# Attention layer: the split of the score maxima moved from VectorE to GpSimd, and SyncE's queue reordered

## What was changed

The negative parts of the maxima were made by two operations of VectorE at slot 10 (first half) and after slot 19 (second half). Now GpSimd makes positive parts at slot 12 and at slot 1 of the next step, and ScalarE changes the sign in its copy of the row. VectorE waits for the parts before it overwrites the maxima. In SyncE's queue the store of the reciprocals comes after the copies of the key's parts, the first half's row ahead of the key stack's loads, and the load of the scale behind them. The reciprocals move from slot 8 to slot 13, and GpSimd's multiplication by the scale from slot 16 to slot 1 of the next step, for all batches but the last. In the channel mix, the late transposes use the bank of the key product instead of that of the output.

```diff
--- before.py
+++ after.py
@@ -605,7 +605,7 @@
 
     def bank_at(h):
 
-        return 2 if h < AT_SHARED else BK_OUT
+        return 2 if h < AT_SHARED else BK_K
 
     def vector(dve):
         def step(s, u):
@@ -693,8 +693,6 @@
             if live(s):
                 pe.wait_ge(k_act_ok, s + 1)
                 upto(pe, y_ok, s)
-                if live(f) and f >= AT_SHARED:
-                    pe.wait_ge(aT_ok, f + 1)
                 for t in range(T):
                     last = nc.tensor.matmul(ps[:, BK_OUT, t * D:t * D + D], k_act[:, t * P:t * P + P],
                                             w_v[:, :], start=True, stop=True)
@@ -716,7 +714,7 @@
                                                 start=first, stop=not first)
                 last.then_inc(r_mm, 1)
             if live(h) and h >= AT_SHARED:
-                pe.wait_ge(y_ok, s + 1)
+                pe.wait_ge(relu_ok, f + 1)
                 turn(h)
 
         return step
@@ -953,8 +951,6 @@
                     if live(g):
                         turn(g, 1)
                         lay_out(g, 0, 0, u)
-                    if live(p):
-                        store_rsums(p)
                     if live(s):
                         store_group(s, 0)
                     if live(g):
@@ -968,16 +964,19 @@
                         if live(s):
                             sp.sem_inc(core.tick, 1)
                         load_stacks(g, 0, 0, u)
-                    if live(p):
-                        load_scale(p)
                     if live(s):
                         store_group(s, 1)
                     if live(g):
                         lay_out(g, 1, 1, u)
                         lay_out(g, 1, 2, u)
-                        load_stacks(g, 0, 1, u)
+                    if live(p):
+                        store_rsums(p)
                     if live(m):
                         load_top_row(m, 0, 1 - u)
+                    if live(g):
+                        load_stacks(g, 0, 1, u)
+                    if live(p):
+                        load_scale(p)
                     if live(s):
                         store_group(s, 2)
                     if live(g):
@@ -1001,6 +1000,8 @@
                 def reduce_unit(m, n):
 
                     dve.wait_ge(top_mm, SLOTS * m + n + 1)
+                    if n % (SLOTS // 2) == 0:
+                        upto(dve, parts_ok, 4 * m - 2 + n // (SLOTS // 2) * 2)
                     banks = ps[:, BK_TOP + n % 2 * 2:BK_TOP + n % 2 * 2 + 2, :]
                     (qt, h, _), *more = top_unit_parts(n, 0)[0]
                     if qt == 3:
@@ -1013,18 +1014,6 @@
                                                  banks.rearrange("p i (h c) -> p i h c", h=2), AXX)
                     r.then_inc(top_ok, 1)
 
-                def split_top(m, half):
-
-                    k = 2 * m + half
-                    dve.wait_ge(top_ok, SLOTS * m + SLOTS // 2 * (half + 1))
-                    upto(dve, row_mm, k - 1)
-                    src = top[:, :, half * HH:half * HH + HH]
-                    nc.vector.tensor_scalar(top_parts[:, half, :, 0, :], src, -1.0, None, ALU.mult).then_inc(parts_ok, 1)
-                    dve.wait_ge(parts_ok, 2 * k + 1)
-                    nc.vector.scalar_tensor_tensor(top_parts[:, half, :, 1, :], src, -1.0,
-                                                   top_parts[:, half, :, 0, :], ALU.mult,
-                                                   ALU.subtract).then_inc(parts_ok, 1)
-
                 def rotate_cos(g, w):
 
                     k = 2 * g + w
@@ -1055,10 +1044,8 @@
                                 rotate_cos(g, w)
                             if live(g) and n == slot + 1:
                                 rotate_sin(g, w)
-                        if live(p) and n == 8:
+                        if live(p) and n == 13:
                             invert_sums(p)
-                        if live(m) and n == 10:
-                            split_top(m, 0)
                         if live(done) and n == 11:
                             dve.wait_ge(y_ok, done + 1)
                             take_stats(core, ln_y, lambda t: y[:, t, :])
@@ -1078,8 +1065,6 @@
                             take_stats(core, ln_x, lambda t: x[:, l, t, :], range(2 * (n - 4), 2 * (n - 3)))
                         if live(l) and n == 9:
                             aggregate(core, dve, ln_x, l)
-                    if live(m) and SLOTS - 1 in slots:
-                        split_top(m, 1)
 
                 nc.vector.memset(ones[:, :], 1.0).then_inc(made, 1)
                 mix_step = mix.vector(dve)
@@ -1123,6 +1108,17 @@
                         nc.gpsimd.tensor_tensor(parts[:, 2, :], rest[:, :], parts[:, 1, :],
                                                 ALU.subtract).then_inc(rest_last_ok, 1)
 
+                def split_top(m, half):
+
+                    k = 2 * m + half
+                    pool.wait_ge(top_ok, SLOTS * m + SLOTS // 2 * (half + 1))
+                    upto(pool, row_mm, k - 1)
+                    src = top[:, :, half * HH:half * HH + HH]
+                    nc.gpsimd.tensor_copy(top_parts[:, half, :, 0, :], src).then_inc(parts_ok, 1)
+                    pool.wait_ge(parts_ok, 2 * k + 1)
+                    nc.gpsimd.tensor_tensor(top_parts[:, half, :, 1, :], src, top_parts[:, half, :, 0, :],
+                                            ALU.subtract).then_inc(parts_ok, 1)
+
                 def keep_causal(s, n):
 
                     j = n % 5
@@ -1143,11 +1139,17 @@
                     nc.gpsimd.tensor_tensor(o_T[:, :], heads[:, :], scale[:, :], ALU.mult).then_inc(o_T_ok, 1)
 
                 def step(s, u, slots=range(SLOTS)):
-                    l, g, p, done = s + 3, s + 2, s - 1, s - 2
+                    l, g, m, p, done = s + 3, s + 2, s + 1, s - 1, s - 2
                     for n in slots:
                         if live(s):
                             keep_causal(s, n)
-                        if live(p) and n == 16:
+                        if live(s) and n == 1:
+                            split_top(s, 1)
+                        if live(m) and n == 12:
+                            split_top(m, 0)
+                        if live(done) and done < B - 1 and n == 1:
+                            scale_heads(done)
+                        if p == B - 1 and n == 16:
                             scale_heads(p)
                         if live(g):
                             for w, slots_of in enumerate(((4, 6, 8), (9, 10, 13))):
@@ -1213,7 +1215,7 @@
                     k = 2 * b + half
                     act.wait_ge(row_mm, k + 1)
                     upto(act, row_in, 32 * k)
-                    nc.scalar.copy(top_row[:, :], shared_bf[0:2 * HH, 0:N]).then_inc(row_ok, 1)
+                    nc.scalar.mul(top_row[:, :], shared_bf[0:2 * HH, 0:N], -1.0).then_inc(row_ok, 1)
 
                 def step(s, u, slots=range(SLOTS)):
                     l, g, m, p, done = s + 3, s + 2, s + 1, s - 1, s - 2
```

## The computation

```python
# channel mix (second layer)
xr, xk = mu_r * x + (1 - mu_r) * x_prev, mu_k * x + (1 - mu_k) * x_prev
out = sigmoid(xr @ W_r) * (square(relu(xk @ W_k)) @ W_v)
# causal attention (third layer): 16 heads of 8 channels
q, k = rope(heads(x @ Wq.T)), rope(heads(x @ Wk.T))
scores = einsum("bhtd,bhsd->bhts", q, k) / sqrt(8)
attn = softmax(where(causal, -inf, scores))        # row maximum subtracted first
out = einsum("bhts,bhsd->bhtd", attn, v) @ Wo.T
```

## Baseline

| | before |
|---|---|
| median of 3 runs | 1377.08 us (1371.97 to 1383.13) |
| the profiled execution's own time | 1380.91 us |
| its span | 1379.0 us |
| TensorE, VectorE, ScalarE, GpSimd busy | 91%, 80%, 60%, 48% |
| TensorE busy, 560 to 900 us | 310.9 of 340 us, granted clock 0.94 |
| VectorE, ScalarE, GpSimd busy, 560 to 900 us | 301.8, 271.4, 214.5 us |
| mix, 240 to 375 us: output products (L699) waiting for the transposed copy (L664) | 4.1 us, 3 waits |
| GpSimd multiplication by the scale (L1143) | 1276 ns, 16 times |
| load of the scale (L941), 256 KB | issued at 737.4 us in the step shown below |

### Its profile

How to read it: one execution, slowest core, us unless ns; L and a number is a source line. 1 busy time by engine, 2 the same in 40 slices (tenths; PEclk the granted TensorE clock), 3 DMA queues, 4 the chain that set the end, 5 groups by cost and what they waited for, 6 DMA issues and landing times.

```text
span 1379.0 us, 29411 instructions
## 1 busy us (share of the span) xinstructions
PE 1252.0 (91%) x10276; PEld 745.7 (54%) x10276; DVE 1103.3 (80%) x3037; ACT 824.3 (60%) x1524; POOL 662.4 (48%) x970
## 2 busy tenths in 40 slices
PE   6998999887879999988998899898999999999997
PEld 4666666655534444444444444442667667666674
DVE  6999997766788789988898899886787777777763
ACT  3444444665458778877787788786454453444443
POOL 4545544666545556656666666646233222222211
PEclk9999999998889999999999999998999999999999
DMA  6000000012324445545554555511000000000000
GB/s 196 26 2 1 1 1 1 3 39 77 92 68 149 126 141 157 160 143 154 152 162 145 153 157 157 153 60 51 18 9 16 9 9 16 9 11 14 9 17 16
DMA packets 79735, 99.23 MB, mean 72 GB/s; under 512 B 11685, under 2 KB 56165, under 8 KB 79589
## 3 DMA queue, kind: packets, MB, share of 16 engines
q1 hardware_dynamic: 79588, 97.36, 23.7%
HBM read 41.69 MB, written 46.66 MB: 64 GB/s over the span
## 4 chain that ended last, share of the span: by engine, by line
PE 63%; DVE 14%; DMA 7%; issue 6%; ACT 4%; SPq 3%; POOL 3%; POOLq 0%; DVEq 0%; ACTq 0%
PE ps L1329 7%; PE ps L1275 5%; PE ps L537 5%; PE ps L1884 4%; PE ps L1817 4%; PE ps L1928 4%; PE ps L1918 4%; PE ps L1908 4%; DMA att_laid_out<-att_prep 3%; DVE att_stacks L266 3%; PE ps L1830 3%; PE ps L1289 2%; PE ps L514 2%; PE ps L524 2%; PE ps L529 2%
## 5 line engine op out<-in xcount | busy, mean ns | idle before, releaser
L1193 ACT ACTIVATE att_e<-ps 128x512 f32<-128x512 f32 x640 | 348.9, 601 | 78.7 <-PE ps L1275 75.2
L1137 POOL TENSOR_SCALAR_AFFINE_SELECT att_e<-att_e 128x512 f32<-128x512 f32 (+1 forms) x320 | 174.6, 547 | 190.4 <-ACT att_e L1193 187.3
L1275 PE MATMUL ps<-att_stacks 50*128 50x384 bf16 (+3 forms) x1024 | 224.9, 315 | 44.7 <-ACT att_e L1193 17.2
L1289 PE MATMUL ps<-att_stacks 48*128 48x384 bf16 (+3 forms) x1024 | 219.4, 314 | 8.1 <-DVE att_top L1010 3.9
L1329 PE MATMUL ps<-att_e,att_v 128*32 128x256 f32 (+2 forms) x2560 | 218.2, 415 | 1.9 <-issue 0.5
L1007 DVE TENSOR_REDUCE att_top<-ps 128x2 f32<-128x1024 f32 x128 | 155.5, 1218 | 45.5 <-PE ps L1309 42.8
L1275 PEld LDWEIGHTS ps<-att_stacks 50*128 50x128 bf16 x1024 | 67.0, 96 | 226.9 <-issue 106.6
L1009 DVE TENSOR_REDUCE att_top<-ps 128x2 f32<-128x768 f32 x128 | 121.8, 952 | 23.1 <-PE ps L1309 21.2
L1509 DVE TENSOR_REDUCE moe_top<-ps 128x1 f32<-128x512 f32 x128 | 84.3, 680 | 14.0 <-PE ps L1810 14.0
L1309 PEld LDWEIGHTS ps<-att_future_bf 64*128 64x128 bf16 x1280 | 77.1, 99 | 28.5 <-issue 7.0
L1309 PE MATMUL ps<-att_future_bf 64*128 64x128 bf16 (+1 forms) x1280 | 85.4, 210 | 0.0
(11 more groups left out here) (199 smaller groups left out, 2825.2 us busy)
## 6 DMA issues: line engine op xcount, KB each, us to landing
att_stacks<-att_laid_out SPq DMA_DIRECT2D x128, 192.0 KB
att_o_laid<-att_o_groupT SPq DMA_DIRECT2D x64, 256.0 KB, 2.7
att_laid_out<-att_prep SPq DMA_DIRECT2D x32, 384.0 KB, 3.0
att_prep<-att_prep SPq DMA_DIRECT2D x64, 128.0 KB, 2.4
att_laid_out<-att_prep SPq DMA_DIRECT2D x32, 256.0 KB, 3.0
x<-in_x SPq DMA_DIRECT2D x16, 256.0 KB, 3.1
att_laid_out<-att_prep SPq DMA_DIRECT2D x32, 128.0 KB, 3.1
att_o_heads<-att_o_laid SPq DMA_DIRECT2D x16, 256.0 KB, 3.4
```

The lines of the kernel that those rows point to most:

```text
L1137: nc.gpsimd.affine_select(blocks, blocks, pattern, ALU.is_ge, 0.0, 0, -1).then_inc(causal_ok, 1)
L1193: nc.scalar.activation(e[:, j, i * N:i * N + N], ps[:, BK_SCORE + i, :], ACT.Exp, scale=DH ** -0.5).then_inc(exp_ok, 1)
L1275: last = nc.tensor.matmul(ps[:, BK_SCORE + i, c:c + N - tile * P], k_stack[rows, u, pair, tile * P:tile * P + P], q_stack[rows, u, pair, t ...
L1289: nc.tensor.matmul(top_bank(n, i)[:, c:c + (qt + 1) * P], q_stack[rows, u, head // 2, qt * P:qt * P + P], k_stack[rows, u, head // 2, 0:(q ...
```

## Forecast, written ahead of the run

The prediction took transfers, mostly at each attention step's start, to cause nearly all idle time of a 91% busy TensorE. From 1377 us it took 21 us (about 14 steps) and 2 us (mixed steps): 1354 us, range 1336 to 1373 us.

## On the chip

The kernel now needs 1.6% less time.

| | before | after |
|---|---|---|
| median | 1374.82 us (1371.97 to 1383.13, 4 runs) | 1356.46 us (1346.70 to 1356.82, 4 runs) |
| ratio, 95% interval | | 0.9836 [0.9802, 0.9870] |
| span of the profiled execution | 1379.0 us | 1354.6 us |

What follows compares the result with a forecast made beforehand.

Steps and rivals of the forecast that it cites:

- The waits for the two transfers make 3.3 us a step: Attention steps, 560 to 900 us: TensorE's idle 29 us is nearly all waits for stacks and row, 3.3 us a step.
- The forecast gain of 1.5 us a step: Attention steps: net of row issues, scale load and GpSimd's splits, 1.5 us in about 14 steps, 21 us.
- The row's issues come off the tail, 1.4 us: Step's end, SyncE's queue: the row is issued while the copy is in flight, taking two issues, 1.4 us, off the tail.
- No scale load ahead: 0.5 to 1 us a step, an estimate: Step's end: the 256 KB scale load no longer stands ahead of the copy to DRAM, estimated to save 0.5 to 1 us.
- The splits cost GpSimd 0.6 us a step, and VectorE's 1.1 us shows little: Ahead of GpSimd's last remainder: two splits add 0.6 us to the chain; VectorE loses 1.1 us a step, little showing.
- The mix gives 2 us: Second layer's mixed steps: output products no longer wait for the transposed copy (4.1 us in 3 waits), saving 2 us.
- The scale could come too late for slot 1: Loss case: late scale delays GpSimd's multiplication ahead of the masks, splits hold up transposes; 2 us a step, 1384 us.

## Review

### Why the prediction held, and where its parts did not

The forecast was 1354 us in a range of 1336 to 1373; 1356.46 us was measured. The total came out well, and its division did not, so that its closeness is in good part luck.

The main cause of the gain is the place of the scale's load. SyncE's queue used to issue these 256 KB shortly ahead of the copy of the key's last parts to DRAM. That copy must land before the stacks of the next batch can be loaded, and TensorE waits for them at the start of each step. With only the scale's group moved (store and load behind the copy, reciprocals at slot 13, multiplication one step later), the kernel took 0.9865 of the time before, 18 of 1369 us. With a useless load of 256 KB put back in the old place it took 0.9948, so 11 of these 18 us hang on that load; the multiplication's place alone gave nothing (1.0011), and what gave the other 7 us was not isolated. The stack loads were issued 3.73 us after GpSimd's last remainder (its last operation on the key's parts) before, 2.59 us with the group moved, and 3.62 us with the useless load. The Trainium skill, "DMA: Bandwidth & Descriptors", section "Queues, rings and completion order", says that each DMA engine consumes the descriptors of a ring in ring order. The runs agree: with a load of 256 KB ahead, the stack loads behind the copy go out 1.0 to 1.1 us later than with it moved away.

- **"The waits for the two transfers make 3.3 us a step."** This reading counted stalls twice, once at the weight load and once at the product behind it: 18.6 and 11.7 us. From 560 to 900 us TensorE's products waited 12.6 us for transfers, 1.4 us a step, and 6.9 us for ScalarE and 7.0 us for VectorE. The forecast gain of 1.5 us a step was thus more than all the waits for transfers that there were. In the fourteen steps between ScalarE's 2nd and 30th copy of the row they fell from 16.4 to 7.2 us, 0.7 us a step.
- **"The row's issues come off the tail, 1.4 us."** This was the largest step of the sum, and it failed. With the row alone ahead of the stacks the ratio was 0.9971 [0.9947, 0.9994], 3 to 4 us in all and 0.3 us a step. The products' waits for the row (15.5 us) vanished, and those for the stacks rose from 0.9 to 13.8 us. The prediction had said that TensorE then waits for the stacks, and yet counted the issue time in full. It left out the stacks' own landing: in the chain of the kernel after a stack load lands 4.5 us behind its issue. Nor are the row's issues off the way once the copy lands earlier: in 11 of 14 steps of the kernel after the stack loads follow them within 0.1 us, at a mean of 2.66 us behind GpSimd's last remainder, against 2.59 us with only the scale's group moved and the row left behind.
- **"No scale load ahead: 0.5 to 1 us a step, an estimate."** The mechanism was right. The landing of 3.1 us from which it was worked out is not the scale's: the page gives it for the load of `x`, also of 256 KB, and the scale's load has a median of 4.4 us. With the group moved the stacks were issued 1.1 us earlier behind the remainder, and the group gave 18 us, 1.3 us a step: 13.3 us less idle time in the traces of fourteen steps (41.8 to 28.5 us) and a higher clock. These two executions lie 29.5 us apart and the medians 18, so the trace's figures are upper ones.
- **Left out: TensorE's clock.** With the scale's group moved, the same 5580 products also took 14.8 us less busy time (460.4 to 445.6), at a granted clock of 0.98 instead of 0.94. In the kernel before, seven waits for the row of 1.76 to 2.87 us at a step's start were each followed by 3.4 us at a clock of 0.50 to 0.67, most of it the lower level of 1.2 GHz. In the kernel after, the eight waits for stacks at products were 0.29 to 1.64 us long, and the clock behind each was 1.00. The clock also fell behind waits for ScalarE, behind seven of them in the kernel before and eight in the one after. In the kernel after 10.6 of the 19.9 us that the fourteen steps lost are busy time. This unpriced term made up for the row's overpriced one.
- **"The splits cost GpSimd 0.6 us a step, and VectorE's 1.1 us shows little."** They took 0.46 us. With the splits back on VectorE the ratio was 0.9838, that of the whole change (0.9836). The second half holds: 15 us of VectorE's time were removed for nothing. A cost on GpSimd is possible and not shown: in one series, the kernel with the scale's group alone took 1351.12 us, and the one that had also the splits on GpSimd and the row ahead took 1357.30 us, but their ratios' intervals still touch ([0.9830, 0.9899] and [0.9886, 0.9937]).
- **"The mix gives 2 us."** The wait of 4.1 us went away, and the wait for the same copy at the next product rose from 14.4 to 15.5 us. The larger part of the gain came behind it, in the first attention step: 28.7 us before and 23.7 us after, 26.3 us with only the mix's bank put back. Up to the second copy of the row that trace and the one of the kernel after differ by 3.1 us. The timed difference isn't settled: 1357.30 us with the bank put back and 1356.46 us for the kernel after, but ratios of 0.9911 and 0.9836 to different series of the kernel before.
- **"The scale could come too late for slot 1."** It didn't: in the fourteen steps of the kernel after, GpSimd had no idle time ahead of the multiplication, which took 1.28 us as before. Nor did the splits at slot 12 hold up the transposes: TensorE's idle time at their weight loads was 7.6 us, and 7.3 us before. In the tail behind the last copy of the row the later multiplication may be what cost 3.9 us (446.5 to 450.4). All kernels with it had a tail of 448.3 to 451.8 us, those without it 446.5 and 446.8. In the kernel after, the rows show one wait of 1.4 us of the output product for this multiplication there. No run took the tail apart.

### What to carry to other kernels

When a wait ends with a transfer, look up the queue from it: a large transfer issued shortly ahead, which nobody needs soon, can delay the one that everybody waits for, though the rows never name it as the cause. Moving a small last transfer forward is worth only the gap to the one that lands next. Count a stall once, at the products, before you promise how much of it a change can take away. And price TensorE's waits twice, once as idle time and once as the half-rate clock that can follow them.

### What was not expected of the hardware

- Seven waits of 1.76 to 2.87 us for the row at the start of a step were each followed by 3.4 us at a granted clock of 0.50 to 0.67, and the eight waits of 0.29 to 1.64 us for the stacks in the kernel after by 1.00. Length alone does not settle it: elsewhere 1.89 us were followed by 1.00, and 1.20 us by 0.59. In the kernel after the clock gave about as much of the fourteen steps' gain as the idle time did, 10.6 against 9.3 us.
- With a load of 256 KB ahead in the same queue, the loads that had to await the copy behind it (128 KB, to DRAM) were issued 1.0 to 1.1 us later.
- VectorE's normalisation of `z` (128x128, f32) took 628 ns in the mean while GpSimd's multiplication ran at slot 16, and 447 ns when that ran at slot 1. The Trainium skill, "SBUF — State Buffer", section "SBUF: two separate sides", says that the two engines share a pair of ports under an exclusive lock, which a VectorE operation in a 2-port mode needs, so that the loser waits for the other's whole instruction; the two means fit that, though no run shows the mode. It moved nothing at the end: 1.0011 of the time.
